# Two-layer graph network on one core: transposing probabilities from their own chunk, and keeping layer-1 y on chip

## The edit

The product of a chunk with adj goes into one of two small float32 buffers (`product_sb`); the two halves are written over the chunk itself in `probs` and the transpose reads them there, so no `stage` slot is waited for. In return whatever overwrites the chunk, a load of stored scores or the mask of fresh ones, waits until its transpose is complete (`pT_in[c]`), and the loads are issued two chunks later. y's halves are written straight into `y_hi` and `y_lo` (which lie over g) in an order given by `place`, after the scores no longer read those columns. Its store, its loads and their waits are gone; the evictions of y stand later in the step.

```diff
+PRODUCTS = 2
+def place(j):
+    return j % SUPER * CHUNKS + j // SUPER
...
+        product_sb = shared[:, 4096:6144].bitcast(f32).rearrange("p (s n) -> p s n", s=PRODUCTS)
+        halves = probs[:, :].bitcast(f16).rearrange("p (c h n) -> p c h n", c=CHUNKS, h=2)
...
 def load_scores(i, c):
-                sp.wait_ge(pT_lo_made, (i - 1) * CHUNKS + c + 1)
+                sp.wait_ge(pT_in[c], i * 16)
 def transpose_probs(i, c):
-                                       stage[:, n % STAGES].rearrange("p h n -> p (h n)")).then_inc(pT_in[c], 16)
+                                       halves[:, c].rearrange("p h n -> p (h n)")).then_inc(pT_in[c], 16)
-            def store_y(i): ...
-            def load_y_early(j): ...
 def step(i):          # the DMA queue's
-                    if i + 1 < TILES and c < (i + 1) // SUPER:
-                        load_scores(i + 1, c)
+                    if i + 1 < TILES and 2 <= c < 2 + (i + 1) // SUPER:
+                        load_scores(i + 1, c - 2)
...
-                    if i >= TILES - SUPER and c < CHUNKS - 1 and i < TILES - 1:
-                        load_y_early((i - (TILES - SUPER)) * CHUNKS + c)
+                if i + 1 < TILES:
+                    for c in range(CHUNKS - 2, (i + 1) // SUPER):
+                        load_scores(i + 1, c)
...
 def p_hi_of(i, c):    # ScalarE
-                if n >= STAGES:
-                    act.wait_ge(pT_in[(n - STAGES) % CHUNKS], ((n - STAGES) // CHUNKS + 1) * 16)
-                nc.scalar.activation(stage[:, n % STAGES, 0], probs[:, c * CW:(c + 1) * CW], ACT.Copy,
+                nc.scalar.activation(halves[:, c, 0], product_sb[:, n % PRODUCTS], ACT.Copy,
 def y_hi_of(i):
-                nc.scalar.activation(y_out[:, 0] if i < TILES - 2 else y_hi[:, i], y_ps, ACT.Copy,
+                act.wait_ge(score_done, computed(i // SUPER * SUPER + SUPER - 1, CHUNKS - 1) + 1)
+                nc.scalar.activation(y_hi[:, place(i)], y_ps, ACT.Copy,
...
 def mask_scores(i, c):   # VectorE, a fresh chunk
                     dve.wait_ge(score_done, computed(i, c) + 1)
+                    wait_from(dve, pT_in[c], i * 16)
 def times_adj(i, c):
-                nc.vector.tensor_tensor(piece, piece, ring[n % RING][:, c % 4 * CW:(c % 4 + 1) * CW], ALU.mult).then_inc(probs_made, 1)
+                wait_from(dve, pT_lo_made, k - PRODUCTS + 1)
+                nc.vector.tensor_tensor(product_sb[:, k % PRODUCTS], probs[:, c * CW:(c + 1) * CW], ring[n % RING][:, c % 4 * CW:(c % 4 + 1) * CW], ALU.mult).then_inc(probs_made, 1)
 def normalise1(i):
-                wait_from(dve, y_stored, min(i, TILES - 2) * 16)
+                wait_from(dve, h1T_done, i)
 def step(i):          # VectorE: the next tile's masks one chunk later, y_lo at c == 3
-                        if 3 <= c < 3 + min((i + 1) // SUPER, MASKED_EARLY):
-                            mask_scores(i + 1, c - 3)
+                        if 4 <= c < 4 + min((i + 1) // SUPER, MASKED_EARLY):
+                            mask_scores(i + 1, c - 4)
...
-            pe.wait_ge(y_in_early, (SUPER - 1) * (CHUNKS - 1) * 2 * 16)
-            pe.wait_ge(y_in_late, 4 * 16)
+            pe.wait_ge(y_lo_made, TILES - 2)
```

More of the change, by code:

```diff
@@ L39 @@
 SCORE_BANKS = 3
-STAGES = 2
+PRODUCTS = 2
 MASKED_EARLY = 4
@@ L86, in build_program @@
     adj_16_dram = nc.dram_tensor("adj_16_scratch", (TILES, P, 2 * N), bf16, kind="Internal").ap()[:, :, 0:N]
-    y_dram = nc.dram_tensor("y_scratch", (TILES, P, 2, D), f16, kind="Internal").ap()
     scores_dram = nc.dram_tensor("scores_scratch", (TILES, P, N), f32, kind="Internal").ap()
@@ L145, in build_program @@
         node_products = h1T[:, :, :, :].rearrange("p h k n -> p (h k n)").bitcast(f32)
-        y_out = h1_sb[:, :].bitcast(f16).rearrange("p (h d) -> p h d", h=2)
         edge_hl = shared[:, 0:4096].rearrange("p (h k n) -> p h k n", h=2, k=KD)
@@ L152, in build_program @@
         penalty = shared[:, 2048:4096].bitcast(bf16).rearrange("p (s n) -> p s n", s=2)
-        stage = shared[:, 4096:6144].rearrange("p (s h n) -> p s h n", s=STAGES, h=2)
+        product_sb = shared[:, 4096:6144].bitcast(f32).rearrange("p (s n) -> p s n", s=PRODUCTS)
+        halves = probs[:, :].bitcast(f16).rearrange("p (c h n) -> p c h n", c=CHUNKS, h=2)
         raw = shared[:, 6144:8192].bitcast(f32).rearrange("p (s n) -> p s n", s=2)
@@ L245, in build_program @@
         y_lo_made = sem("y_lo_made")
-        y_stored = sem("y_stored")
-        y_in_early = sem("y_in_early")
-        y_in_late = sem("y_in_late")
         adjT_in_first = [sem(f"adjT_in_first{t}") for t in range(GT)]
@@ L331, in store_x1 @@
                 sp.dma_start(x1_dram[i], x_sb[:, :]).then_inc(x1_out, 16)
-            def store_y(i):
-                sp.wait_ge(y_lo_made, i + 1)
-                sp.dma_start(y_dram[i], y_out).then_inc(y_stored, 16)
             def next_x(i):
@@ L350, in store_scoresT @@
                               scoresT_sb[:, m % 2]).then_inc(scoresT_out[m % 2], 16)
-            def load_y_early(j):
-                for hl, to in ((0, y_hi), (1, y_lo)):
-                    sp.dma_start(to[:, j, :], y_dram[j, :, hl, :]).then_inc(y_in_early, 16)
             def step(i):
@@ L358, in step @@
                     store_x1(i - 2)
[L359 to L363, removed]
                 if i:
@@ L379, in step @@
                         next_x(i - 1)
-                    if i == 1 and c == 4:
-                        pass
-                    if i >= TILES - SUPER and c < CHUNKS - 1 and i < TILES - 1:
-                        load_y_early((i - (TILES - SUPER)) * CHUNKS + c)
+                if i + 1 < TILES:
+                    for c in range(CHUNKS - 2, (i + 1) // SUPER):
+                        load_scores(i + 1, c)
             for q in range(QUARTERS):
@@ L402, in _ @@
             load_adjT(0, 0, 0, adjT_in_first[0])
-            store_y(TILES - 3)
             load_adjT(0, 1, 0, adjT_in_first[1])
[L405 to L411, removed]
             next_x(TILES - 1)
@@ L574, in step @@
                 R = i // SUPER
-                if i >= 3:
-                    y_hi_of(i - 3)
                 for c in range(R + 1, CHUNKS):
@@ L592, in step @@
                 p_hi_of(i, 1)
+                if i >= 3:
+                    y_hi_of(i - 3)
                 if i + 1 < TILES:
@@ L805, in times_adj @@
                 dve.wait_ge(exp_made, exp_count(i, c))
-                piece = probs[:, c * CW:(c + 1) * CW]
-                nc.vector.tensor_tensor(piece, piece, ring[n % RING][:, c % 4 * CW:(c % 4 + 1) * CW], ALU.mult).then_inc(probs_made, 1)
+                k = i * CHUNKS + c
+                wait_from(dve, pT_lo_made, k - PRODUCTS + 1)
+                nc.vector.tensor_tensor(product_sb[:, k % PRODUCTS], probs[:, c * CW:(c + 1) * CW], ring[n % RING][:, c % 4 * CW:(c % 4 + 1) * CW], ALU.mult).then_inc(probs_made, 1)
             def p_lo_of(i, c):
@@ L811, in p_lo_of @@
                 dve.wait_ge(pT_hi_made, n + 1)
-                lo_of(stage[:, n % STAGES, 1], probs[:, c * CW:(c + 1) * CW], P_SCALE, stage[:, n % STAGES, 0], pT_lo_made)
+                lo_of(halves[:, c, 1], product_sb[:, n % PRODUCTS], P_SCALE, halves[:, c, 0], pT_lo_made)
             STATS0 = GROUPS * GROUP_STATS
@@ L842, in y_lo_of @@
                 dve.wait_ge(y_hi_made, i + 1)
-                early = i < TILES - 2
-                lo_of(y_out[:, 1] if early else y_lo[:, i], y_ps, Y_SCALE / (H_SCALE * W_SCALE),
-                      y_out[:, 0] if early else y_hi[:, i], y_lo_made)
+                lo_of(y_lo[:, place(i)], y_ps, Y_SCALE / (H_SCALE * W_SCALE), y_hi[:, place(i)], y_lo_made)
             def make_row_fac(i):
@@ L867, in step @@
                     make_x1(i - 2)
-                if i >= 3:
-                    y_lo_of(i - 3)
                 for c in range(min(R, MASKED_EARLY), CHUNKS):
@@ L901, in step @@
                             normalise1(i - 2)
+                        if c == 3 and i >= 3:
+                            y_lo_of(i - 3)
                         if c == 5:
@@ L1095, in add_rows @@
                         last = nc.tensor.matmul(banks[:, slot * GT + t, :], adjT_grp[slot][t][:, j * P:(j + 1) * P],
-                                                y[:, j, :], start=(j == 0 and m == 0), stop=(j == TILES - 1 and m == 1))
+                                                y[:, place(j), :], start=(j == 0 and m == 0), stop=(j == TILES - 1 and m == 1))
                 if blocks[-1] == TILES - 1:
                     last.then_inc(z_done, 1)
-            pe.wait_ge(y_in_early, (SUPER - 1) * (CHUNKS - 1) * 2 * 16)
-            pe.wait_ge(y_in_late, 4 * 16)
+            pe.wait_ge(y_lo_made, TILES - 2)
             pe.wait_ge(adjT_in_first[0], 16)
@@ L1142, in _ @@
                         last = nc.tensor.matmul(banks[:, 2, :], exact_adjT[:, j * P:(j + 1) * P],
-                                                exact_y[j // (TILES // 2)][:, j % (TILES // 2), :],
```

(1 more changed line is left out.)

## What the kernel has to compute

```python
# x: 4096 x 512, adj: 4096 x 4096 of 0.0 and 1.0, all float32
def layer0(x, adj, weight, bias, node_w, edge_w):
    node_att = softmax(x @ node_w, axis=0)
    h = x @ edge_w
    e = where(adj > 0, h @ h.T, -9e15)          # 4096 x 4096, symmetric before the mask
    edge_att = softmax(e, axis=1)
    return adj * (node_att * edge_att) @ (x @ weight) + bias

def layer1(x, adj, weight):
    return relu((adj @ x) @ weight)

x = x + layer0(relu(layernorm(x)), adj, ...)
x = x + layer1(relu(layernorm(x)), adj, weight1)
```

## Where the time went without the edit

| what | value |
|---|---|
| median of three runs | 1903.47 us |
| the profiled execution: its own time / its span | 1908.44 / 1906.6 us |
| TensorE matmul busy | 1826.3 us (96%) |
| VectorE busy / ScalarE busy | 987.5 / 660.2 us |
| ScalarE idle before the casts into `stage` (L561), waiting for DMA transposes | 358.7 us |
| VectorE idle before the low halves (L656), waiting for those casts | 198.8 us |
| DMA packets' time on the main queue | 66.5% of 16 engines' span |
| one low half on VectorE (L656) / one mask (L799) / one product with adj (L807) | 715 / 689 / 683 ns |
| one reduction of half a row of adj (L788, two in a step) | 2277 ns |
| start of that reduction in step 28 / in step 31 | 1308.13 / 1411.62 us |

### One profiled run, no edit

One profiled execution on the slowest core, in us unless ns is written; L12 is line 12 of the kernel. 1 busy time (PEld: TensorE's weight loads), 2 busy tenths in 40 slices (PEclk: granted clock), 3 DMA queues, 4 the chain that ended last, 5 costly groups with the idle time before them and its releaser, 6 DMA issues.

```text
span 1906.6 us, 23851 instructions
## 1 busy us (share of the span) xinstructions
PE 1826.3 (96%) x8710; PEld 869.6 (46%) x8710; DVE 987.5 (52%) x2067; ACT 660.2 (35%) x1062; POOL 70.4 (4%) x80
## 2 busy tenths in 40 slices
PE   6999969999999999999999999998879999999998
PEld 3444434444444444444444444444334444444444
DVE  7765445556655566666777778787872000000000
ACT  3322444444444454445444445453430000000000
POOL 0000000000000000000000000000000000000000
PEclk9999989999999999999999999999999999999999
DMA  5101366676677778888888989999999835454400
GB/s 187 46 22 50 94 157 170 171 186 178 176 190 204 177 177 199 211 208 212 219 213 230 224 226 244 249 241 268 283 218 223 215 87 129 105 132 105 110 17 22
DMA packets 542326, 322.78 MB, mean 169 GB/s; under 512 B 412176, under 2 KB 477200, under 8 KB 534032
## 3 DMA queue, kind: packets, MB, share of 16 engines
q1 hardware_dynamic: 542224, 321.46, 66.5%
HBM read 133.17 MB, written 87.56 MB: 116 GB/s over the span
## 4 chain that ended last, share of the span: by engine, by line
PE 70%; DMA 11%; DVE 7%; ACT 5%; issue 4%; SPq 3%; DVEq 0%; POOL 0%; ACTq 0%; POOLq 0%
PE banks L970 25%; PE banks L1095 23%; PE banks L1048 19%; DMA arena<-shared 9%; PE banks L976 3%; ACT probs L540 2%; DVE shared L656 2%; ACT shared L561 2%; SPq L326 1%; DMA scores_scratch<-scoresT_sb 1%; DVE probs L799 1%; DMA adj_scratch<-shared 1%; SPq L354 1%; DVE odd_half L788 1%; DVE probs L807 1%
## 5 line engine op out<-in xcount | busy, mean ns | idle before, releaser
L1048 PE MATMUL banks<-s_hi,arena 128*128 128x512 f16 x2048 | 634.1, 382 | 0.0
L1048 PE MATMUL banks<-s_lo,arena 128*128 128x512 f16 x1024 | 391.0, 382 | 0.0
L1048 PEld LDWEIGHTS banks<-s_hi,arena 128*128 128x128 f16 x2048 | 201.9, 99 | 235.9 <-issue 6.9
L561 ACT ACTIVATE shared<-probs 128x512 f16<-128x512 f32 x256 | 160.5, 627 | 368.9 <-DMA arena<-shared 358.7
L656 DVE SCALAR_TENSOR_TENSOR shared<-probs,shared 128x512 f16<-128x512 f32 x256 | 182.5, 715 | 200.2 <-ACT shared L561 198.8
L944 DVE TENSOR_TENSOR s_lo<-s_lo,probs 128x512 f32<-128x512 f32 x32 | 22.1, 692 | 403.6 <-ACT s_lo L625 391.0
L970 PE MATMUL banks<-gT_hi 128*128 128x512 f16 x576 | 219.3, 381 | 1.4 <-DVE s_lo L656 1.4
L970 PE MATMUL banks<-gT_lo,gT_hi 128*128 128x512 f16 x576 | 219.2, 381 | 0.0
L970 PE MATMUL banks<-gT_hi,gT_lo 128*128 128x512 f16 x576 | 219.1, 380 | 0.0
L1095 PE MATMUL banks<-gT_hi,arena 128*128 128x512 f16 x512 | 194.1, 379 | 0.0
L1095 PE MATMUL banks<-gT_hi,s_hi 128*128 128x512 f16 x512 | 194.1, 379 | 0.0
(11 more groups left out here) (88 smaller groups left out, 1600.6 us busy)
## 6 DMA issues: line engine op xcount, KB each, us to landing
arena<-in_adj SPq DMA_DIRECT2D x64, 1024.0 KB, 6.3
adj_scratch<-shared SPq DMA_DIRECT2D x128, 256.0 KB, 5.5
scores_scratch<-scoresT_sb SPq DMA_DIRECT2D x112, 256.0 KB, 2.3
probs<-scores_scratch SPq DMA_DIRECT2D x112, 256.0 KB, 3.6
arena<-in_x SPq DMA_DIRECT2D x8, 1024.0 KB, 5.5
x_sb<-in_x SPq DMA_DIRECT2D x32, 256.0 KB, 4.2
x_scratch<-x_sb SPq DMA_DIRECT2D x32, 256.0 KB, 5.7
probs<-x_scratch SPq DMA_DIRECT2D x8, 1024.0 KB, 6.1
```

Source lines behind the costliest of these rows:

```text
L561: nc.scalar.activation(stage[:, n % STAGES, 0], probs[:, c * CW:(c + 1) * CW], ACT.Copy, scale=P_SCALE).then_inc(pT_hi_made, 1)
L1048: last = nc.tensor.matmul(att_ps[i % 2], pT[:, c, h, b, :], s[:, j, :], start=(j == 0 and m == 0), stop=(j == TILES - 1 and m == 2))
```

## Forecast, written ahead of the run

The prediction took TensorE to bound the kernel nearly everywhere, its attention-stage idle time being winnable. Gains of 10, 3 and 1 us made 14, less 2 for crowded transposes: 12 us, to 1891 us, range 1875 to 1907.

## Measured

The kernel now needs 4.5% more time.

The change made the kernel slower: 1988.09 us (median of four runs, 1986.53 to 1993.28) against 1904.01 us before (here also of four), a ratio of 1.0449 with a 95% interval of 1.0423 to 1.0475. The profiled execution after has a span of 1984.7 us.

The account below looks back on a forecast made before the run.

Parts of the forecast that it names:

- TensorE's idle time in the attention stage: Attention stage: all the change can win, 4.75 us from 900 to 1100, 4.9 to 1200, 6.9 to 1300, 12.9 to 1390.
- Two stage slots pace the chunks: Late steps, 34.5 us with 27.2 VectorE work: slot pacing goes, 2.5 us saved in each of four steps, 10 us.
- small terms: Attention stage before the last four steps: 3 us won from 1100 to 1300, and 1 from 900 to 1100.
- The new wait: Tiles 28 to 31: last stored chunk's load awaits its transpose, holding its mask some 4 us; step near 32 us.
- y's transfers: y's stores and loads: hidden, since layer 1 starts without a gap; worth under 1 us through a lighter DMA queue.
- The strongest way to the other side: Twelve late steps: later-landing transposes cost 2 us each, half the gain lost, about 1915 us; chance of slower 0.16.

## Looking back

### Why the prediction was wrong

The forecast was 1891 us, faster; the kernel took 1988.09. The main cause of the loss is the new order of loads against masks. Each load of stored scores is issued two chunks later in the DMA queue's step. The masks of chunks 0 to 3, within a step, stand only one chunk later on VectorE, in front of the low half that the next transpose, and so the next load, wait for. The masks of chunks 4 to 6, at the start of the next step, did not move at all. This order put alone into the kernel before costs 95 us (1998.5 against 1903.4), more than the whole change loses. Moving the loads back by one chunk in the changed kernel, with every other wait kept, gives 1911.7 us, 76 us less.

- *TensorE's idle time in the attention stage is what can be won or lost.* Right. Of the 78 us that the profiled span grew, matmul-busy time is 18.6 (1826.3 to 1844.9) and the rest is idle time of TensorE; its waits in the attention stage grew from 38.8 to 101.0 us.
- *Two stage slots pace the chunks, and the change takes that away; with small terms it wins 14 us.* The mechanism was right: VectorE's waits for the casts fell from 198.8 to 47.7 us. The worth was read from late steps as if nothing else would take the place of this wait. At one and the same order of loads and masks (both one chunk later than before), the kernel took 1920.0 us with slots and 1911.7 with the halves in place, 8 us, with intervals that just overlap. At the change's own order no gain shows: from 1998.5 us with the order alone to 1988.1 with everything is 10 us, less than the 17 us that the part on y brings by itself; why the parts do not add up there stays open.
- *The new wait, for a chunk's transpose to land before its load goes out, holds only the last stored chunk, some 4 us in each of the last steps.* This is the step that failed, twice. The wait that it priced cost nothing: in the profile after, no load's issue and no mask waited for a landed transpose, since a load issued two chunks later finds it landed (with the loads one chunk sooner the queue did wait for it, 12.7 us in 17 waits). And the other half of the edit got no term in the sum: the shift from chunk c to chunk c + 2, which touches every loaded chunk from tile 4 on. In a late step before, the first three loads had 4.3, 4.7 and 6.5 us from issue to mask, and the median load landed in 3.9. These loads went out 2.9 us apart, so the first two had less than one chunk of slack. After, VectorE waited 195.9 us for loads, at 88 of 112, against 0.7 before. A late step grew from 34.5 us to 40.4 (the reduction of half a row starts at 1367.60 in step 28 and at 1488.78 in step 31), where 32 was forecast.
- *y's transfers were hidden and worth under 1 us.* Wrong in size. The part on y alone made the kernel 17 us faster, 1886.4 us; with its traffic put back it took 1898.3. That layer 1 starts without a gap says only that the last transfers land in time. The transfers delayed the DMA transposes, in two ways that no run took apart. The transposes landed in 3.6 us (median, 1308 to 1390 us) without them, in 4.3 before and in 4.6 with the traffic put back. And they waited behind the transfers in the queue. In the kernel before, the low half made at 1354.17 (0.69 us) was ready at 1354.86, and its transpose was issued at 1357.35, behind a load of adj and two loads of y; the queue's timeline before reads:

```profile
1353.94 0.71 SPq L320 DMA_DIRECT2D probs<-scores_scratch  x1
1354.69 0.46 SPq L300 DMA_DIRECT2D arena<-in_adj  x1
1355.20 1.57 SPq L354 DMA_DIRECT2D gT_hi<-y_scratch  x1
1356.82 0.43 SPq L354 DMA_DIRECT2D gT_lo<-y_scratch  x1
1357.35 1.54 SPq L326 DMA_TRANSPOSE arena<-shared  x1
```

- *The strongest way to the other side: full DMA engines make the transposes land later, 1915 us.* The side was right and the mechanism wrong. The transposes landed sooner, 3.1 us against 4.4, and the engines' share fell, from 1.03 to 0.69 between 1200 and 1300 us. Where VectorE waits for a load while the DMA has time to spare, as here, the load was issued too late.

The Trainium skill, "DMA: Bandwidth & Descriptors", section "Rules for kernel authors", says to issue a transfer early, compute, and wait for its semaphore late, so that the fixed cost overlaps. The runs agree, and show how steep the edge is: one chunk of distance, 2.9 us between two loads before, was worth 76 us over the kernel.

### What to carry to other kernels

When an edit moves both the issue of a transfer and its user, subtract the two positions, and hold the slack left, for every iteration and every user that it touches, against the measured landing time. Users that stand elsewhere may not have moved: here loads and masks that were both shifted by one chunk still cost 34 us, and all waits for loads fell on the masks at the start of the next step, which had stayed. A user that stands ahead of work which releases the next issue turns each late landing into a loop. A DMA queue's issue time is a resource too: here transfers whose landing nobody waited for delayed the ones issued behind them, and putting them back cost 12 us. Changes that bring two independent parts are worth timing apart: here one part was worth 17 us and was buried under the other.

### What the runs showed of the hardware

The gaps cost TensorE twice. The same 8710 matmuls were busy 18.6 us longer after the change, and the mean granted clock of the span fell from 0.990 to 0.969. Before, from 290 to 700 us, TensorE was busy for all 410 us and had a clock of 1.00 (the 2.4 GHz level); after, the window from 1400 to 1500, with 34 us of TensorE idle time (single waits of up to 13.1 us from 1300 to 1510), had 0.82, a mean of stretches at 2.4 and at 1.2 GHz. The Trainium skill, "TensorE: Matmul & The Clock Gate", section "What's actually happening", says that the default state of this clock is throttled and that activity releases it. The two traces agree in that the clock was full where TensorE had no gap and lower where it had many.

After, the 112 loads of 256 KB landed in 2.7 us at least, 3.8 in the median and 8.2 at most; before, in 2.7, 3.6 and 7.3. The one in the chain above took 7.01 us; it went out 3 us after a load of 1 MB of adj on the same queue and between two transposes, and no run shows which of them held it. It fell on a mask with no slack, so here the slack had to cover more than the median.
